# The range test and the first four loads of a sampling loop move into the block ahead of it

### What is the reference?

```python
off = conv(x, offset_w, stride=16) + offset_b        # (32, 512, 5, 5)
dy, dx = off[:, 0::2], off[:, 1::2]                  # one pair per kernel point
py, px = base_y + dy, base_x + dx
y0, x0 = floor(py), floor(px)
sampled = sum over the four corners (y0, y0+1) x (x0, x0+1) of
          x[:, corner_y, corner_x] * (1 - |py - corner_y|) * (1 - |px - corner_x|)   # zero outside the image
out = einsum('bhwkc,ock->bohw', sampled, Wk)
h = gelu(batchnorm(out)).reshape(B, O, 25).transpose(0, 2, 1)
```

### Which lines change?

The seven small instructions of the range test are moved from a block of their own into the end of the `offsets` block, on VectorE and TensorE. SyncE, behind `load_rest` and a wait for the saves of the tiles 0 to 3, issues the places and strips of the sampling steps 0 to 3 in the same block, before the flag is known. In the sampling block it goes on with step 4. The semaphores of these loads are now made with the tokenizer's buffers.

```diff
@@ -1470,6 +1470,14 @@
 PER_BANK = 512 // (IMG_PER_TILE * CHANNELS * WINDOW_X)
 
 
+def load_step(sp, k, ins, ho, t, p):
+
+    places = k.rel_d[0].rearrange("t j r (h w) c -> t h (j r) (w c)", h=GRID)[t][ho]
+    sp.dma_start(k.hat_y[0:ROWS_Y, p].rearrange("q w c -> q (w c)"),
+                 places.unsqueeze(1).to_broadcast([IMG_PER_TILE * COPIES, WINDOW // COPIES, GRID * KPOINTS])).then_inc(k.loads["near"]["places"][p], 16)
+    sp.dma_start(k.strip[0:ROWS_Y, p], ins["strips"][ho][t]).then_inc(k.loads["near"]["pixels"][p], 16)
+
+
 def offsets(tw, k, w, load_rest):
 
 
@@ -1478,7 +1486,8 @@
     s = {x: tw.sem("offsets_" + x) for x in names}
     loaded = [tw.sem(f"offsets_patches_loaded_{p}") for p in range(2)]
     saved = [tw.sem(f"offsets_rel_saved_{p}") for p in range(2)]
-    strip_cleared = tw.sem("strip_cleared")
+    strip_cleared, hat_y_cleared = tw.sem("strip_cleared"), tw.sem("hat_y_cleared")
+    reduced, compared, joined, far_turned, far_known = (tw.sem("far_" + x) for x in ("reduced", "compared", "joined", "turned", "known"))
     B = 2
 
     def n(t):
@@ -1489,7 +1498,10 @@
             step(2 * pair, 0, pair)
             step(2 * pair + 1, 1, pair)
 
-    with tw.scratch(), nc.psum_tensor("ps_conv", [P, 2, 512], F32) as ps_conv, nc.psum_tensor("ps_turn", [P, 2, 512], F32) as ps_turn:
+    with tw.scratch(), nc.psum_tensor("ps_conv", [P, 2, 512], F32) as ps_conv, nc.psum_tensor("ps_turn", [P, 2, 512], F32) as ps_turn, nc.psum_tensor("ps_far", [1, 512], F32) as ps_far:
+        extreme = tw.sb("far_extreme", [TILE_TOKENS, 2, 2])
+        outside = tw.sb("far_outside", [TILE_TOKENS, 2, 2])
+        any_row = tw.sb("far_any_row", [TILE_TOKENS, 1])
         patches = tw.sb("patches", [P, 2, SLABS, TILE_TOKENS])
         pos = tw.sb("pos", [TILE_TOKENS, 2, 2, KPOINTS])
         rel = tw.sb("rel", [TILE_TOKENS, 2, 2, KPOINTS])
@@ -1505,6 +1517,11 @@
 
                 tiles(sp, step)
                 load_rest(sp)
+                sp.wait_ge(strip_cleared, 1)
+                sp.wait_ge(hat_y_cleared, 1)
+                sp.wait_ge(s["rel_saved"], n(SAMPLE_BUFFERS - 1))
+                for p in range(SAMPLE_BUFFERS):
+                    load_step(sp, k, ins, 0, p, p)
 
             @block.tensor
             def _(pe):
@@ -1533,6 +1550,8 @@
                 convolve(TILES - 1, 1, TILES // 2 - 1)
                 turn(TILES - 2, 0)
                 turn(TILES - 1, 1)
+                pe.wait_ge(joined, 1)
+                nc.tensor.transpose(ps_far[:, 0:TILE_TOKENS], any_row[:], tw.identity[0:TILE_TOKENS, 0:TILE_TOKENS]).then_inc(far_turned, 1)
 
             @block.vector
             def _(dve):
@@ -1561,6 +1580,17 @@
 
                 tiles(dve, step)
                 dve.wait_ge(s["range"], n(TILES - 1))
+                nc.vector.tensor_reduce(extreme[:, 0], k.range[:, 0].rearrange("n t a -> n a t"), AX_X, ALU.min).then_inc(reduced, 1)
+                nc.vector.tensor_reduce(extreme[:, 1], k.range[:, 1].rearrange("n t a -> n a t"), AX_X, ALU.max).then_inc(reduced, 1)
+                dve.wait_ge(reduced, 2)
+                nc.vector.tensor_scalar(outside[:, 0], extreme[:, 0], 0.0, None, ALU.is_lt).then_inc(compared, 1)
+                nc.vector.tensor_scalar(outside[:, 1, 0:1], extreme[:, 1, 0:1], float(WINDOW - 1), None, ALU.is_gt).then_inc(compared, 1)
+                nc.vector.tensor_scalar(outside[:, 1, 1:2], extreme[:, 1, 1:2], float(WINDOW_X - 1), None, ALU.is_gt).then_inc(compared, 1)
+                dve.wait_ge(compared, 3)
+                nc.vector.tensor_reduce(any_row[:], outside[:].rearrange("n a b -> n (a b)"), AX_X, ALU.max).then_inc(joined, 1)
+                dve.wait_ge(far_turned, 1)
+                nc.vector.tensor_reduce(k.far[:], ps_far[:, 0:TILE_TOKENS], AX_X, ALU.max).then_inc(far_known, 1)
+                dve.wait_ge(far_known, 1)
 
             @block.scalar
             def _(act):
@@ -1583,7 +1613,7 @@
 
                 nc.gpsimd.memset(k.strip[:], 0.0).then_inc(strip_cleared, 1)
                 pool.wait_ge(strip_cleared, 1)
-                nc.gpsimd.memset(k.hat_y[ROWS_Y // QUAD * QUAD:P], 0.0)
+                nc.gpsimd.memset(k.hat_y[ROWS_Y // QUAD * QUAD:P], 0.0).then_inc(hat_y_cleared, 1)
                 tiles(pool, step)
 
 
@@ -1600,7 +1630,7 @@
     BUFFERS = SAMPLE_BUFFERS
     sems = {kind: {x: tw.sem(f"{kind}_{x}") for x in names} for kind in (NEAR, FAR)}
 
-    loads = {kind: {x: [tw.sem(f"{kind}_{x}_loaded_{p}") for p in range(BUFFERS)] for x in ("places", "pixels")} for kind in (NEAR, FAR)}
+    loads = k.loads
     moved, saved, cleared = tw.sem("places_moved"), tw.sem("places_saved"), tw.sem("samples_cleared")
     last_cleared = tw.sem("last_hat_x_cleared")
     cols = IMG_PER_TILE * CHANNELS * WINDOW_X
@@ -1614,11 +1644,11 @@
                 for p in range(BUFFERS):
                     step(first + ho * TILES + BUFFERS * group + p, ho, BUFFERS * group + p, p, wy, wx)
 
-    def near_or_far(eng, step, before_far=None, at_end=None):
+    def near_or_far(eng, step, before_far=None, at_end=None, near_pass=None):
 
         far = eng.value_load(k.far[0:1, 0:1], min_val=0, max_val=1)
         with eng.If(far == 0):
-            one_pass(eng, lambda *a: step(NEAR, *a), 0, 0, 0)
+            near_pass() if near_pass else one_pass(eng, lambda *a: step(NEAR, *a), 0, 0, 0)
             if at_end:
                 at_end(NEAR, GRID * TILES)
         with eng.Else():
@@ -1644,7 +1674,6 @@
 
         moved_places = product[0:TILE_TOKENS].rearrange("q b n -> q (b n)")[:, 0:TILES * KPOINTS].rearrange("q (t n) -> q t n", t=TILES)
 
-        any_far(tw, k)
         with nc.psum_tensor("ps_rows", [P, 2, 4, 512], F32) as ps, nc.Block() as block:
 
             @block.sync
@@ -1652,17 +1681,27 @@
                 def step(kind, i, ho, t, p, wy, wx):
                     n = B + i + 1
                     sp.wait_ge(sems[kind]["rows_in_psum"], n - BUFFERS)
-                    version = 0 if kind == NEAR else wy + 1
-                    places = k.rel_d[version].rearrange("t j r (h w) c -> t h (j r) (w c)", h=GRID)[t][ho]
+                    if kind == NEAR:
+                        load_step(sp, k, ins, ho, t, p)
+                        return
+                    places = k.rel_d[wy + 1].rearrange("t j r (h w) c -> t h (j r) (w c)", h=GRID)[t][ho]
                     sp.dma_start(hat_y[0:ROWS_Y, p].rearrange("q w c -> q (w c)"),
-                                 places.unsqueeze(1).to_broadcast([IMG_PER_TILE * COPIES, WINDOW // COPIES, GRID * KPOINTS])).then_inc(loads[kind]["places"][p], 16)
-                    if kind == NEAR:
-                        sp.dma_start(strip[0:ROWS_Y, p], ins["strips"][ho][t]).then_inc(loads[kind]["pixels"][p], 16)
-                    else:
-                        for j in range(IMG_PER_TILE):
-                            sp.dma_start(window[WINDOW * j:WINDOW * (j + 1), p, j], ins["windows"][wy][wx][t][j]).then_inc(loads[kind]["pixels"][p], 16)
+                                 places.unsqueeze(1).to_broadcast([IMG_PER_TILE * COPIES, WINDOW // COPIES, GRID * KPOINTS])).then_inc(loads[FAR]["places"][p], 16)
+                    for j in range(IMG_PER_TILE):
+                        sp.dma_start(window[WINDOW * j:WINDOW * (j + 1), p, j], ins["windows"][wy][wx][t][j]).then_inc(loads[FAR]["pixels"][p], 16)
+
+                def near_pass():
+                    for t in range(BUFFERS, TILES):
+                        step(NEAR, t, 0, t, t % BUFFERS, 0, 0)
+                    with sp.Fori(1, GRID) as ho:
+                        with sp.Fori(0, TILES // BUFFERS) as group:
+                            for p in range(BUFFERS):
+                                step(NEAR, ho * TILES + BUFFERS * group + p, ho, BUFFERS * group + p, p, 0, 0)
 
                 def store_places():
+                    for p in range(BUFFERS):
+                        for what in ("places", "pixels"):
+                            sp.wait_ge(loads[NEAR][what][p], 16)
                     for wy in range(COVER_Y):
                         sp.wait_ge(moved, wy + 1)
                         for j in range(IMG_PER_TILE):
@@ -1670,7 +1709,7 @@
                                 sp.dma_start(k.rel_d[1 + wy].rearrange("t j r n c -> j r n t c")[j][r], moved_places[TOKENS * j:TOKENS * (j + 1)]).then_inc(saved, 16)
                     sp.wait_ge(saved, 16 * COVER_Y * IMG_PER_TILE * COPIES)
 
-                near_or_far(sp, step, store_places)
+                near_or_far(sp, step, store_places, near_pass=near_pass)
 
             @block.scalar
             def _(act):
@@ -1772,36 +1811,6 @@
                 near_or_far(dve, step, move_places)
 
 
-def any_far(tw, k):
...
 def project_and_norm(tw, k, w, load_late):
 
     nc = tw.nc
@@ -1894,6 +1903,7 @@
 
         self.strip = tw.sb("strip", [P, SAMPLE_BUFFERS, IMG_PER_TILE, CHANNELS, SPAN])
         self.samples = tw.sb("samples", [P, KHALVES, CHANNELS, IMAGES * TOKENS])
```

(1 more changed line is left out.)

### Where does the old version spend its time?

One profiled execution on the slowest core, in us unless ns is written; L12 is line 12 of the kernel. 1 busy time (PEld: TensorE's weight loads), 2 busy tenths in 40 slices (PEclk: granted clock), 3 DMA queues, 4 the chain that ended last, 5 costly groups with the idle time before them and its releaser, 6 DMA issues. The chain is left out here.

```text
span 1246.9 us, 25536 instructions
## 1 busy us (share of the span) xinstructions
PE 920.1 (74%) x10115; PEld 776.2 (62%) x10115; DVE 579.6 (46%) x1238; ACT 385.7 (31%) x675; POOL 299.5 (24%) x290
## 2 busy tenths in 40 slices
PE   4927777769971994588985578577759999387593
PEld 1427777448861994477875566465549999265572
DVE  1529999445435322665442336454470111355364
ACT  0149888021221220244234223242301212133132
POOL 2048888123103331331110010100113322200100
PEclk9969999867775998699887589576686999668597
DMA  3559887581007562000000700000415994100000
GB/s 117 156 143 224 210 208 194 130 209 32 2 1 222 141 143 64 1 2 2 2 1 1 170 3 3 1 3 2 118 54 132 248 240 75 31 3 2 1 3 22
DMA packets 66087, 103.38 MB, mean 83 GB/s; under 512 B 15980, under 2 KB 49952, under 8 KB 65984
## 3 DMA queue, kind: packets, MB, share of 16 engines
q1 hardware_dynamic: 57504, 93.75, 30.3%
q0 software_dynamic: 5120, 4.88, 2.1%
q10 hardware_dynamic: 3360, 3.28, 0.8%
HBM read 91.84 MB, written 10.58 MB: 82 GB/s over the span
## 5 line engine op out<-in xcount | busy, mean ns | idle before, releaser
L1727 PE MATMUL ps_rows<-stage_strip,stage_hat_y 128*128 128x144 f32 x800 | 109.9, 294 | 40.0 <-DVE stage_product L1758 27.4
L1727 PEld LDWEIGHTS ps_rows<-stage_strip,stage_hat_y 128*128 128x128 f32 x800 | 102.6, 194 | 47.4 <-issue 21.2
L1758 DVE TENSOR_TENSOR stage_product<-ps_rows,stage_hat_x 128x1296 f32<-128x1296 f32 x80 | 68.5, 898 | 15.1 <-PE ps_rows L1727 15.1
L1709 POOL TENSOR_SCALAR stage_hat_x<-stage_hat_x 128x480 f32<-128x480 f32 x41 | 74.3, 1814 | 3.0 <-ACT stage_hat_x L1684 3.0
L1766 DVE TENSOR_REDUCE stage_samples<-stage_product 128x1440 f32 x40 | 66.2, 1655 | 9.3 <-DVE stage_product L1758 9.3
L2534 DVE TENSOR_TENSOR L_ffnhid<-L_ffnact_gate,L_ffnbank_u 128x300 f32<-128x300 f32 x32 | 15.0, 467 | 119.0 <-ACT L_ffnact_gate L2552 119.0
L1681 ACT ACTIVATE stage_hat_y<-stage_hat_y,stage_w_minus_row 80x1280 f32<-80x1280 f32 x40 | 54.5, 1364 | 30.9 <-DMA stage_hat_y<-places_y 30.6
L1515 PE MATMUL ps_conv<-stage_w_offset_w,stage_patches 128*100 128x512 f32 x96 | 45.1, 623 | 17.2 <-DMA stage_patches<-in_patchesT 17.2
L1699 POOL TENSOR_TENSOR stage_hat_x<-stage_pos_xT,stage_w_window_x 128x240 f32<-128x240 f32 x80 | 48.5, 627 | 19.2 <-DVE stage_product L1758 17.5
L1686 ACT ACTIVATE stage_hat_y<-stage_hat_y 80x1280 f32<-80x1280 f32 x40 | 50.2, 1255 | 0.0
L1093 PE MATMUL L_attnbank_q<-L_attnhT,L_attnwq 97*128 97x200 f32 x192 | 43.3, 373 | 6.9 <-DVE L_attnqT L1256 6.7
(11 more groups left out here) (428 smaller groups left out, 2208.3 us busy)
## 6 DMA issues: line engine op xcount, KB each, us to landing
stage_hat_y<-places_y SPq DMA_DIRECT2D x40, 400.0 KB
stage_strip<-in_strips SPq DMA_DIRECT2D x40, 315.0 KB
L_ffn_win<-in_L_ffn_Win SPq DMA_DIRECT2D x10, 1152.0 KB
stage_L_ffn_win<-in_L_ffn_Win SPq DMA_DIRECT2D x6, 1152.0 KB
L_ffnranks<-stage_ranks SPq DMA_DIRECT2D x16, 400.0 KB
L_ffn_win<-in_L_ffn_Win SPq DMA_DIRECT2D x8, 768.0 KB
L_ffn_wout<-in_L_ffn_Wout SPq DMA_DIRECT2D x10, 576.0 KB
stage_L_ffn_wout<-in_L_ffn_Wout SPq DMA_DIRECT2D x6, 576.0 KB
```

The source lines that it names most:

```text
L1709: nc.gpsimd.tensor_scalar(x, x, 1.0, 1.0, ALU.min, ALU.subtract).then_inc(s["hat_x"], 1)
L1727: mm = nc.tensor.matmul(ps[:, p % 2, bank, at * cols:(at + 1) * cols], hat_y[:, p, g, h * P:(h + 1) * P], rhs.rearrange("q j c x -> q (j c ...
L1758: last = nc.vector.tensor_tensor(split(product[:, p % 2, slots.start * cols:slots.stop * cols]), ps[:, p % 2, banks, 0:used * cols].rearra ...
```

### How long did it take before?

| | |
|---|---|
| time, median of 3 runs | 1248.55 us (1248.15 to 1251.9) |
| time of the profiled execution, and its span | 1248.73 us, 1246.9 us |
| VectorE in the sampling loop: product (L1758) and sum (L1766) | 80 of 898 ns and 40 of 1655 ns |
| idle of VectorE before L1758, in all 40 steps | 15.1 us, of which 15.07 before the first, at 90.84 us |
| SyncE issues in `offsets`: last patches, next layer's weights | until 52.2 us; 52.44 to 57.65 us (ten transfers, 1,210 KB) |
| size of one tile's patches; of one tile's saves | 300 KB; 400 KB |
| ScalarE issues the saves of the tiles with index 4, 5, 6, 7 | 52.17 to 54.1, 57.48 to 59.7, 63.55 to 65.4, 67.08 to 69.3 us |
| loads of one sampling step: places, strip | 400 KB, 315 KB |

### Faster or slower?

Slower: a run takes 0.70% more time than it did.

| | before | after |
|---|---|---|
| time, median of 11 executions each | 1248.97 us | 1258.36 us |
| lowest, highest | 1237.19, 1263.63 | 1252.03, 1277.19 |
| the profiled execution: time, span | 1248.73, 1246.9 | 1254.11, 1252.3 |

The ratio of after to before is 1.0070, 95% interval 1.0044 to 1.0096: slower by 8.7 us, between 5.5 and 12.0. A few disturbed executions are left out of the ratio, but not out of the medians.

A forecast was written before the change was run, and what follows sets the result against it. The prediction took VectorE to bound the sampling loop, so its first product's shift sets the total: +12.2 - 5.9 = +6.3 us gives 1254.9 us, stated as 1254.5 if engines lose a little less to each other; range 1242.3 to 1258.5.

The forecast's parts named there:

- the new loads would take the saves' time: In the offsets block: 2.93 MB of early loads queue beside the last four tiles' saves, whose engines have no spare time.
- the saves would lose the whole 12.2 us of the loads' own time: End of the offsets block: early loads push the saves and the block's end back 12.2 us, from 72.8 to 85.0.
- the moved test takes 1.9 us off the path: Before the sampling block: the range test's own block, from 74.35 to 76.25 us, goes off the path, saving 1.9 us.
- loaded places bring the first step 4.0 us forward: First sampling step: ScalarE no longer waits for places, taking the first differences at 79.55 instead of 83.58 us, saving 4.0 us.
- +6.3 us: Shift of VectorE's first product in the sampling loop, and of the total: 12.2 us added less 5.9 us saved.

### Why was the prediction right in its direction and what was wrong in it?

**What the measured loss is made of.** What the runs show as the cause of the loss is the overlap of the early loads with the saves of the places, whose landing ends the `offsets` block: it holds the block's end back by 9.5 us. With the range test moved and no early load, the sampling block began 48.0 us after VectorE's first addition; with the four loads as changed, 57.6 us; with the same four loads held back until all saves had landed, 53.3 us. So the loads cost 9.5 us at the block's end, of which 6.7 us remain against the kernel before (50.9), and the loads bring 4.0 us back at once, since the first hats no longer wait for their places. VectorE's first product comes 2.7 us later (2.8 in a second trace), and from there the loop runs at VectorE's pace: the projection behind it starts 209.2 us after VectorE's first addition instead of 206.5. The rest of the measured 8.7 us lies behind the loop, where no kernel's code was changed, and its cause stays open: 6.0 of 8.7 us by this comparison, 1.3 of 4.0 us by a second one of the same two kernels.

**That the new loads would take the saves' time: right.** Between 62 and 70 us the saves moved 0.19 MB beside the loads and 0.92 MB in the kernel before, and VectorE waited 9.63 us for a save that it had not waited for before. The saves alone keep a DMA share of 0.33 to 0.34 at 115 to 120 GB/s. By the Trainium skill, DMA: Bandwidth & Descriptors, section "Why a DMA increments its semaphore by 16 and not by 1", a transfer runs on the largest number of engines up to 16 that divides the slowest dimension of both its sides: 5 for the 25 rows of a save, 16 for the 80 rows of a load. 5 of 16 is 0.31, and the trace's 0.33 to 0.34 is near it. That the five are always the same was not tried.

**That the saves would lose the whole 12.2 us of the loads' own time: wrong in size, it was 9.5.** This is the mis-sized term. The forecast took the saves for stopped while loads ran. But while the first loads ran, from 60 to 62 us, the saves moved 0.21 MB, as many as in the kernel before (0.20 MB), and in the 12 us behind that they still moved 0.30 MB; the 1.14 MB that they fell short of 120 GB/s there are 9.5 us. Why the first 2 us cost nothing isn't shown. By the same page of the Trainium skill, section "Queues, rings and completion order", each engine takes turns between its queues, a packet at a time; the trace agrees, as the saves slow to a fifth from 62 to 70 us (24 instead of 115 GB/s) and don't stop. From 64 to 70 us 369 packets of loads, about 3.8 KB each, ran beside 112 of saves, about 1 KB each; five sixteenths of 369 are 115, so on the saves' five engines the two took turns about one for one, if the loads are spread evenly (an estimate). With the four strips alone loaded early the block ended 3.0 us later, for 44% of the bytes; with one step loaded early, 715 KB or a quarter, 1.6 us later.

**That the moved test takes 1.9 us off the path: right in kind, too small.** With the test moved alone the sampling block began 2.8 us earlier. The forecast counted from the test's first instruction to the first one of the sampling block, which leaves out about 0.9 us between the end of the `offsets` block and that first instruction.

**That loaded places bring the first step 4.0 us forward: right.** From the start of the sampling block to the first product it took 10.6 us after the change and 14.6 before.

**The sum.** The seam is the stretch from the `offsets` block to the first product. Forecast was +6.3 us there, and the same for the total, as the whole change was taken to be the shift of that first product. The seam moved by 2.7 us (12.2 was 9.5, 1.9 was 2.8, 4.0 was 4.0), and the total by 8.7 us (5.5 to 12.0) in the first comparison, by 4.0 us (0.5 less to 8.4 more) in a second one of the same two kernels. So the direction and the mechanism were right, and that the forecast total of 1254.5 us stood near the measurement (1258.36, just inside the range that ended at 1258.5, then 1254.54) is in good part luck: the seam was forecast more than twice too high, and what the layers behind it may add was not forecast at all.

**What stays open: the difference between the seam and the total.** Behind the sampling loop all kernels here run the same code, yet that part took 1007.3 to 1021.4 us in eight traces. The two traces of the changed kernel (1018.2 and 1018.4) and the one of before (1015.0) lie inside that; the longest belongs to the kernel with the test moved alone, whose sampling began earlier than before. Part of the spread is seen in one layer, the expert layer with 1,146 matmuls. The windows view of it, in the kernel with the test moved alone and then in the one with the four strips early:

```profile
870.40:1084.30 213.90, 176.33 (x1146) 163.09 (x1146) 52.53 (x154) 34.17 (x84) 46.48 (x35) 0.84 0.60 131
960.00:1000.00 40.00, 40.00 (x331) 39.83 (x330) 5.14 (x11) 7.76 (x21) 10.81 (x8) 1.00 1.07 235
1000.00:1040.00 40.00, 33.09 (x243) 32.51 (x242) 3.27 (x7) 5.55 (x16) 7.01 (x5) 0.83 0.97 196
```

```profile
867.10:1069.50 202.40, 170.36 (x1146) 157.52 (x1146) 52.63 (x154) 34.31 (x84) 46.55 (x35) 0.86 0.60 138
950.00:990.00 40.00, 40.00 (x331) 39.79 (x329) 5.14 (x11) 8.10 (x23) 12.44 (x9) 1.00 1.06 255
990.00:1030.00 40.00, 40.00 (x336) 39.82 (x334) 4.67 (x10) 7.70 (x23) 8.62 (x7) 1.00 1.00 216
```

The same 1,146 matmuls take 213.9 us and 202.4 us. In the long one 243 matmuls are done in the second stretch of 40 us instead of 336, the granted clock is 0.83 of full speed there instead of 1.00, that is, TensorE spent part of it at 1.2 instead of 2.4 GHz, and TensorE was idle for 6.9 of the 40 us, while DMA, which brings this layer's weights, moved 196 GB/s instead of 216. The changed kernel's profiled execution has the same fault in a milder form, and 207.6 us for the layer:

```profile
875.40:1083.00 207.60, 175.15 (x1146) 162.12 (x1146) 52.56 (x155) 34.21 (x85) 46.48 (x35) 0.85 0.60 135
...
1000.00:1040.00 40.00, 38.27 (x288) 37.81 (x287) 4.67 (x10) 6.61 (x18) 7.87 (x6) 0.90 1.01 219
```

In its second trace the layer took 200.4 us, as in the kernel before (201.1). So the 6.5 us by which this layer was longer in the first of the two traces didn't repeat, and nothing here ties them to the change. That a slower weight transfer lets TensorE run dry and its clock fall is only argued from these rows. Whether the changed kernel has some systematic loss beyond its 2.7 us isn't settled. Both its comparisons lie above 2.7 us, though the interval of the second (0.5 less to 8.4 more) holds it. But so does the comparison of the kernel with the four strips early (9.6 us, at a seam 0.7 us earlier, over ten executions from 1240 to 1273 us). And with a needless clearing of 2 us put behind the range test of the kernel before, nothing of the kind was seen: 0.9 us more, between 3.6 less and 5.4 more.

### What carries over to other kernels?

Before loads are moved to where the DMA engines "are only a third busy", ask which transfers the third belongs to and who waits for them. A transfer of few rows may use few engines and fill those wholly, and a bulk load beside it takes its time although the mean share says there is room. If a block ends with such transfers, issue early only what the first step needs (one step here: 6.3 us earlier at the first product, of which 1.1 us were TensorE's clock, and 0.5% less time, where all four steps lost 2.7 us), or hold the bulk behind them. And in a kernel whose unchanged layers vary by ten microseconds, judge a change of a few by the stretch that it alters, and the total by many executions.

### What did the runs show of the hardware that was not expected?

- The issue of a transfer can be held up for microseconds: two of ScalarE's save issues, about 0.5 us each otherwise, took 7.46 us together while the four early loads ran (8.00 us in the second trace of the same kernel), and ScalarE's next copy stood 7.8 us behind them. With one step loaded early two such issues took 0.73 us. That a full queue ahead of them is the reason isn't shown.
- Between the end of one block and the start of the next, 2.8 us went with a block whose own instructions span 1.4 us.
- The saves got about one packet for each one of the bulk loads on their five engines (the estimate above), and with packets of 1 KB against 3.8 KB that left them a fifth of their rate.
- The first product followed TensorE's first sampling matmul by 5.28 to 5.29 us in five traces (the kernel before, the changed one twice, the test moved alone, the four strips early), at a granted clock of 0.50 of full speed, and by 4.20, 4.31 and 4.57 us in those with one step early, with the four steps behind the saves and with the clearing of 2 us, at 0.66, 0.65 and 0.61. The matmuls are the same, and TensorE had been idle for 9 to 14 us ahead of them each time. So a first product compared between kernels carries up to 1.1 us of clock, while the end of the block doesn't.
